# The first stage of a two-layer graph kernel, unrolled and put in a new order

## The chip, the cores and the metric

The kernel runs on one core of a Trainium2 chip. The metric is the time of one execution on the device in microseconds (us); the median of several executions is compared. TensorE is called PE below, VectorE DVE, ScalarE ACT, GpSimd POOL and SyncE, which only issues transfers here, SP.

## The reference, cut to what matters

Two graph layers run over 4096 nodes with 128 features each and a dense 4096 x 4096 matrix `adj` in which some 0.4% of the entries and the diagonal are not zero.

```python
# first layer; node_adj = edge_adj = adj, and the diagonal is taken out first
node_support = node_adj_norm @ h                       # "neighbour sums"
hp = (node_adj > 0).astype(hW.dtype) @ hW              # for each of 3 heads
hm = (node_adj < 0).astype(hW.dtype) @ hW
e_plus  = leaky_relu(concatenate([hp, hm], 1) @ a)     # "scores"
e_minus = leaky_relu(concatenate([hm, hp], 1) @ a)
att = where(edge_adj > 0, e_plus, NEG_INF); att = where(edge_adj < 0, e_minus, att)
edge_support = softmax(att, 1) * edge_adj @ hW         # summed over the heads
x1 = layernorm(x + de * gru(node_support, h) + dn * gru(edge_support, h))
# second layer
out = layernorm(x1 + relu(normalised(adj + I) @ (x1 @ W.T)))
```

## The kernel before, in words

The program has three stages: `score_phase` (neighbour sums and scores), `attention_phase` (softmax and the weighted sums), and `update_phase` (the two GRU cells, then the second layer). Each engine has its instruction list written out by hand, and semaphores order the engines among each other. The change touches the first stage and one wait of the third.

**The first stage.** The columns of the transposed `adj` are worked in 8 chunks of 512 (`CHUNK`); a chunk is a sum over 32 tiles of 128 rows, and 4 tiles make a group (`GROUP`, 1 MB of `adj`), so there are 8 groups to a chunk and 64 in all. In this text n is the number of a group from 0 to 63, g = n % 8 its place in the chunk, and c its chunk. For each group

- SP loads `adj_t` (L176), in a ring of 4 buffers (`RING`);
- ACT rounds it to `high` (L213) and takes `signs` of it (L214), each in a ring of 4;
- DVE takes the remainder `low` = `adj_t` - `high` (L322) and the mask `negative` from `signs` (L325), each in 2 buffers, and only the second reports `parts_ready`;
- PE waits for `parts_ready` (L390) and does 12 matmuls into `ps_sums` (L395 to L397: x_high with high and with low, x_low with high) and then 8 small ones of 32 columns of weights into `ps_masks` (L405); the last one reports `group_done`, which frees the group's buffers for ACT and DVE.

Between the groups DVE does the work that finishes the chunk before, in its place in the list: at g = 1 `diag_scores` (two operations, L283), at g = 2 `mask_sums` (L289), at g = 3 `neighbour_sums` (L292, L296), and at g = 6 `final_scores` (four operations, L303 to L313). PE does two more matmuls for `ps_diag` at the head of a chunk (L386) and the score sums after the masks of g = 2 (L378, L379). ACT copies those out at g = 5 (L196), and at g = 7 waits for `final_scores` before it stores the results (L198). All engines have a loop from the second or fourth chunk on.

**Ahead of the first group** SP issues the small weights, `x_cols` (x transposed, 2 MB), `x_rows` (2 MB) and the first four groups of `adj`. PE makes `u` from `x_cols` (32 small fp32 matmuls, L368), ACT and DVE split `x_rows` into `x_high` and `x_low` (L227, L259), and DVE splits `u` into bf16 parts (L263 to L273). PE starts the first group when all that is done.

**The third stage** begins with two GRU cells over 8 chunks. ACT rounds the inputs of chunk 0 and the weights (L1471, L1475), then, in its list, the inputs of chunk 1 (L1498), and only then takes the gates of chunk 0 from PSUM (L1482). DVE makes `w_low` (L1598), for which PE waits; before, DVE first waits for `x_rows`, which is first read two chunks later (L1627).

Of the kernel before, what the change touches and what calls it, by code (L numbers as in the profile page):

```python
# [8 lines left out]
F32 = mybir.dt.float32  # L9
F32R = mybir.dt.float32r  # L10
BF16 = mybir.dt.bfloat16
# [4 lines left out]
P = 128  # L16
# [61 lines left out]
def score_phase(nc, io, dram, x_high, x_low, flag):  # L78

    with ExitStack() as stack:
        sbuf, psum, semaphore = memory(nc, stack)
        RING = 4
        x_rows = sbuf("p0_x_rows", [P, TILES, H])
# [10 lines left out]
        adj_t = sbuf("p0_adj_t", [P, RING, GROUP, CHUNK])  # L100
# [3 lines left out]
        negative = sbuf("p0_negative", [P, 2, GROUP, CHUNK], BF16)  # L104
# [20 lines left out]
        in_x = semaphore("p0_in_x")  # L125
        in_x_rows = semaphore("p0_in_x_rows")
        in_adj = [semaphore(f"p0_in_adj{i}") for i in range(RING)]
# [12 lines left out]
        parts_ready = semaphore("p0_parts_ready")  # L140
        group_done = semaphore("p0_group_done")
# [18 lines left out]
        @block.sync  # L160
        def _(sync):
            sync.dma_start(w[:], io["w_t"]).then_inc(in_w, 16)
            sync.dma_start(a[:], io["a"]).then_inc(in_w, 16)
            sync.dma_start(select[:], io["select"]).then_inc(in_w, 16)
            sync.dma_start(select_diag[:], io["select_diag"]).then_inc(in_w, 16)
            sync.dma_start(limit[:], io["limit"]).then_inc(in_w, 16)
            sync.dma_start(x_cols[:], io["x_cols"]).then_inc(in_x, 16)
            sync.dma_start(x_rows[:], io["x"].rearrange("(t p) h -> p t h", p=P)).then_inc(in_x_rows, 16)

            def load_chunk(c):  # L170

                for g in range(GROUPS):
                    slot = g % RING

                    wait(sync, parts_ready, GROUPS * c + g - RING + 1)
                    sync.dma_start(  # L176
                        adj_t[:, slot],
                        io["adj_c"][bass.ds(c, 1), g].rearrange("c p k r -> p (c k) r")).then_inc(in_adj[slot], 16)

            load_chunk(0)  # L180
            with sync.Fori(1, CHUNKS) as c:
                load_chunk(c)

            sync.wait_ge(flag_ready, 1)

        @block.scalar
        def _(act):
            def load_diag(c, half):

                act.dma_start(diag[:, half], io["diag_row"][:, bass.ds(c * CHUNK, CHUNK)]  # L190
                              .broadcast_to([P, CHUNK])).then_inc(in_diag[half], 16)
# [6 lines left out]
            def store(c, half, last):  # L198
                act.wait_ge(sums_ready, c + 1)
                act.dma_start(dram["sums"][:, bass.ds(c * CHUNK, CHUNK)], sums[:, half]) \  # L200
                   .then_inc(out_sums[half], 16)
                act.wait_ge(scores_ready, c + 1)
                act.dma_start(dram["scores"][:, bass.ds(c * CHUNK, CHUNK)], scores[:, half]) \
                   .then_inc(out_scores[half], 16)
                if not last:
                    load_diag(c + 2, half)

            def chunk(c, half, former, last):
                for g in range(GROUPS):
                    slot, n = g % RING, GROUPS * c + g  # L210
                    act.wait_ge(in_adj[slot], 16 * (GROUPS // RING * c + g // RING + 1))
                    wait(act, group_done, n - RING + 1)
                    nc.scalar.copy(high[:, slot], adj_t[:, slot]).then_inc(high_ready, 1)  # L213
                    nc.scalar.activation(signs[:, slot], adj_t[:, slot], ACT.Sign).then_inc(signs_ready, 1)  # L214
                    if former and g == 5:
                        raw_scores(c - 1, 1 - half)
                    if former and g == 7:
                        store(c - 1, 1 - half, last)

            load_diag(0, 0)  # L220
# [3 lines left out]
            act.wait_ge(in_x_rows, 16)  # L224
            for q in range(QUARTERS):
                part = slice(q * TILES // QUARTERS, (q + 1) * TILES // QUARTERS)
                nc.scalar.copy(x_high[:, part], x_rows[:, part]).then_inc(x_high_ready, 1)  # L227
            chunk(0, 0, False, False)
            chunk(1, 1, True, False)
            chunk(2, 0, True, False)  # L230
            chunk(3, 1, True, False)
            with act.Fori(2, CHUNKS // 2 - 1) as i:
                chunk(2 * i, 0, True, False)
                chunk(2 * i + 1, 1, True, False)
            chunk(CHUNKS - 2, 0, True, False)
            chunk(CHUNKS - 1, 1, True, True)
            raw_scores(CHUNKS - 1, 1)
            store(CHUNKS - 1, 1, True)
# [5 lines left out]
        def _(dve):  # L244
# [11 lines left out]
            for q in range(QUARTERS):  # L256
# [5 lines left out]
            dve.wait_ge(u_summed, 1)  # L262
            nc.vector.tensor_copy(u[:], ps_setup[:, 0:TILES * SCORES]  # L263
                                  .rearrange("p (t s) -> p t s", s=SCORES)).then_inc(u_step, 1)
            dve.wait_ge(u_step, 1)
            source = u[:]
            for s in range(SPLITS):
# [1708 lines left out]
```

## Time and profile before

| | |
|---|---|
| median of 3 executions | 1510.1 us (1509.02 to 1510.18) |
| the profiled execution | 1508.47 us |
| its span, first to last instruction | 1506.6 us |
| mean granted clock of PE | 0.963 |
| PE / DVE / ACT / POOL busy | 90% / 87% / 73% / 34% of the span |

The profiled execution is 1.9 us longer than its span and 1.6 us below the median of the timed ones. The first stage reaches from the start to about 300 us, the second to about 1165 us, and the third from there to the end. The busy shares are means over these stages.

### The profile page before, as it was taken

To read this page: it belongs to the slowest core of one execution; us is meant where nothing else is said; L and a number is where in the kernel's file an instruction comes from. 1 tells how busy PE (TensorE), PEld (TensorE's weight loads), DVE (VectorE), ACT (ScalarE), POOL (GpSimd) and SP (SyncE) were. 2 spreads that over 40 slices of the span, in tenths; PEclk is the share of its full clock that TensorE was granted. 3 is DMA by queue.
4 is the path that set the end of the run, shared out by engine and by line. 5 is a ranking of instruction groups with operands and counts; after the bars stand their busy time and mean duration, and the time that the engine had idled before them with its cause. 6 is when DMAs were issued, how large, how long until landed. Compare 5 with 4: busy or idle time off the path is not lost. (4 is left out here: it accounts for less than half of the span.)

```text
span 1506.6 us, 19201 instructions
## 1 busy us (share of the span) xinstructions
PE 1351.4 (90%) x6272; PEld 934.8 (62%) x6272; DVE 1310.6 (87%) x1235; ACT 1105.3 (73%) x1058; POOL 512.7 (34%) x340
## 2 busy tenths in 40 slices
PE   6999999728999999999999999999997486599997
PEld 5655555414666666666666666666665365478886
DVE  4888888745999999999999999999996389978896
ACT  5988899447887887887878878878674365656774
POOL 0000000013555556556556556456554044020100
PEclk9999999958999999999999999999999799899999
DMA  8777777292555555555555555554231533489994
GB/s 299 266 274 269 278 263 273 98 354 75 176 174 167 175 168 158 185 168 163 177 164 173 173 158 186 169 163 132 91 91 51 186 105 128 169 311 353 358 370 168
DMA packets 71891, 295.93 MB, mean 196 GB/s; under 512 B 8812, under 2 KB 14444, under 8 KB 53916
## 3 DMA queue, kind: packets, MB, share of 16 engines
q1 hardware_dynamic: 68108, 288.41, 56.8%
q10 hardware_dynamic: 3696, 6.46, 1.2%
q8 instruction: 43, 0.70, 0.2%
q14 instruction: 44, 0.36, 0.1%
HBM read 288.38 MB, written 6.46 MB: 196 GB/s over the span
## 5 line engine op out<-in xcount | busy, mean ns | idle before, releaser
L693 POOL TENSOR_TENSOR p_weighted_low<-p_weighted,p_weighted_high 128x640 fp32r<-128x640 f32 x256 | 406.5, 1588 | 364.4 <-ACT p_weighted_high L799 364.4
L799 ACT CAST p_weighted_high<-p_weighted 128x1536 fp32r<-128x1536 f32 x256 | 378.4, 1478 | 157.1 <-DVE p_weighted L971 141.8
L971 DVE TENSOR_TENSOR p_weighted<-p_ps_look,p_adj_t 128x1536 f32<-128x1536 f32 x256 | 447.4, 1748 | 21.0 <-PE p_ps_look L1132 19.4
L979 DVE TENSOR_TENSOR p_weighted_low<-p_weighted,p_weighted_high 128x896 fp32r<-128x896 f32 x256 | 337.4, 1318 | 0.5 <-ACT p_weighted_high L799 0.5
L1143 PE MATMUL p_ps_gathered<-p_weighted_high,x_high 128*128 128x512 f32 x768 | 242.4, 417 | 0.0
L1143 PE MATMUL p_ps_gathered<-p_weighted_low,x_high 128*128 128x512 f32 x768 | 226.5, 396 | 0.9 <-POOL p_weighted_low L693 0.5
L1143 PE MATMUL p_ps_gathered<-p_weighted_high,x_low 128*128 128x512 f32 x768 | 227.2, 397 | 0.0
L322 DVE TENSOR_TENSOR p_low<-p_adj_t,p_high 128x2048 fp32r<-128x2048 f32 x64 | 146.4, 2287 | 34.8 <-PE p_ps_masks L405 32.2
L1143 PEld LDWEIGHTS p_ps_gathered<-p_weighted_high,x_high 128*128 128x128 f32 x768 | 134.2, 188 | 60.7 <-issue 29.3
L1143 PEld LDWEIGHTS p_ps_gathered<-p_weighted_low,x_high 128*128 128x128 f32 x768 | 144.6, 188 | 38.1 <-DVE p_weighted_low L979 1.5
L1143 PEld LDWEIGHTS p_ps_gathered<-p_weighted_high,x_low 128*128 128x128 f32 x768 | 144.8, 188 | 34.0
L1586 DVE TENSOR_TENSOR p_low<-p_adj_t,p_high 128x2048 fp32r<-128x2048 f32 x64 | 144.2, 2287 | 23.8 <-ACT p_high L1555 23.6
L1132 PE MATMUL p_ps_look<-p_chosen,p_table 32*128 32x512 f32 x768 | 129.1, 497 | 17.3 <-DVE p_weighted L971 16.2
L686 POOL TENSOR_TENSOR p_adj_t<-p_adj_t,p_off_diag 128x128 f32<-128x128 f32 x32 | 26.8, 858 | 334.0 <-DMA p_adj_t<-in_adj_c 334.0
L784 ACT ACTIVATE p_mask<-p_adj_t 128x1024 fp32r<-128x1024 f32 x128 | 134.2, 1056 | 8.1 <-POOL p_adj_t L686 5.4
L1555 ACT CAST p_high<-p_adj_t 128x2048 fp32r<-128x2048 f32 x63 | 119.0, 1912 | 26.8 <-DMA p_adj_t<-in_adj_c 26.7
L213 ACT CAST p_high<-p_adj_t 128x2048 fp32r<-128x2048 f32 x64 | 121.5, 1899 | 23.3 <-DVE p_scores L306 17.4
L789 ACT ACTIVATE p_stage<-p_stage 128x1024 f32<-128x1024 f32 x128 | 135.2, 1056 | 0.0
L214 ACT ACTIVATE p_signs<-p_adj_t 128x2048 bf16<-128x2048 f32 x64 | 122.1, 1908 | 0.0
L1839 PE MATMUL p_gate<-p_high,p_scaled_high 128*128 128x512 f32 x256 | 103.1, 403 | 19.4 <-DVE p_scaled_low L1700 10.8
L395 PE MATMUL p_ps_sums<-p_high,x_high 128*128 128x512 f32 x256 | 109.0, 426 | 12.4 <-DVE p_negative L325 12.4
L1132 PEld LDWEIGHTS p_ps_look<-p_chosen,p_table 32*128 32x128 f32 x768 | 48.3, 182 | 104.1 <-DVE p_weighted L971 75.0
(147 smaller groups left out, 1816.9 us busy)
## 6 DMA issues: line engine op xcount, KB each, us to landing
p_adj_t<-in_adj_c SPq DMA_DIRECT2D x138, 1024.0 KB, 5.2
p_stage<-in_adj SPq DMA_DIRECT2D x128, 512.0 KB, 3.8
p_adj_t<-in_adj_c SPq DMA_DIRECT2D x108, 512.0 KB, 3.6
p_diag<-in_diag_row ACTq DMA_DIRECT2D x8, 256.0 KB, 4.1
p_x_cols<-in_x_cols SPq DMA_DIRECT2D x1, 2048.0 KB, 7.8
neighbour_sums<-p_sums ACTq DMA_DIRECT2D x8, 256.0 KB, 3.7
edge_support<-p_support_t ACTq DMA_DIRECT2D x8, 256.0 KB, 2.4
p_inputs<-neighbour_sums SPq DMA_DIRECT2D x8, 256.0 KB, 2.9
```

The costliest lines, as they stand in the source:

```text
L213: nc.scalar.copy(high[:, slot], adj_t[:, slot]).then_inc(high_ready, 1)
L214: nc.scalar.activation(signs[:, slot], adj_t[:, slot], ACT.Sign).then_inc(signs_ready, 1)
L322: nc.vector.tensor_tensor(low[:, g % 2], adj_t[:, slot], high[:, slot].bitcast(F32), ALU.subtract)
L693: nc.gpsimd.tensor_tensor(columns(weighted_low, m)[:, 0:POOL_COLUMNS], columns(weighted, m)[:, 0:POOL_COLUMNS], columns(weighted_high, m)[ ...
L784: nc.scalar.activation(mask[:, i % MASKS], adj_t[:, i % ADJ], ACT.Sign).then_inc(masked, 1)
L789: nc.scalar.activation(stage[:, r % 2], stage[:, r % 2], ACT.Copy, accum_out=row_parts[:, part, t:t + 1]).then_inc(rows_summed, 1)
L799: nc.scalar.copy(weighted_high[:, m % LEAD], weighted[:, m % WEIGHTED]).then_inc(high_ready, 1)
L971: nc.vector.tensor_tensor(weighted[:, m % WEIGHTED], ps_look[:], adj_t[:, i % ADJ, k].unsqueeze(1).broadcast_to([P, HEADS, CHUNK]), ALU.mu ...
L979: nc.vector.tensor_tensor(columns(weighted_low, m)[:, POOL_COLUMNS:], columns(weighted, m)[:, POOL_COLUMNS:], columns(weighted_high, m)[:, ...
L1132: last = nc.tensor.matmul(ps_look[:, h], table[rows, t * P:(t + 1) * P], chosen[rows, c % 2], start=True, stop=True)
L1143: return nc.tensor.matmul(ps_gathered[h][:], x[:, t, :], of[:, slot, h], start=first and t == 0, stop=final and t == LAST)
L1586: nc.vector.tensor_tensor(low[:, slot], adj_t[:, slot], high[:, slot].bitcast(F32), ALU.subtract).then_inc(low_ready, 1)
```

## The change

In the first stage all loops are written out. `adj_t` gets 6 buffers. `parts_ready` becomes `low_ready` and `negative_ready`, and `group_done` becomes `group_summed` and `group_masked`: PE sums group n as soon as `low` of n is there, and does the masks of group n-1 behind the sums of group n. `negative` keeps 2 buffers. The chunk's finishing work on DVE keeps its places behind `negative`; PE's score sums go from g = 2 to g = 3. ACT stores the neighbour sums at g = 6, and the scores two groups into the next chunk, where nothing is waited for. Ahead of the first group, ACT issues the small weights, SP starts with `x_cols` in two halves, then the first group of `adj`, then `x_rows` in two halves; `u` is made and split in two halves, and the roundings of `x` lie between the first two groups. In the third stage the wait for `x_rows` goes behind the cells of chunk 1. Semaphores of a branch of the second stage that is not taken here share those of the other branch.

```diff
+        ADJ = 6
+        NEGATIVES = 2
-        adj_t = sbuf("p0_adj_t", [P, RING, GROUP, CHUNK])
+        adj_t = sbuf("p0_adj_t", [P, ADJ, GROUP, CHUNK])
...
+            def load_adj(n):
+                c, g = divmod(n, GROUPS)
+                if n >= ADJ:
+                    sync.wait_ge(low_ready, n - ADJ + 1)
+                    sync.wait_ge(signs_ready, n - ADJ + 1)
+                sync.dma_start(adj_t[:, n % ADJ], io["adj_c"][c, g]).then_inc(in_adj[n % ADJ], 16)
+            for i in range(2):
+                sync.dma_start(x_cols[:, i * N // 2:(i + 1) * N // 2], io["x_cols"][:, i * N // 2:(i + 1) * N // 2]) \
+                    .then_inc(in_x[i], 16)
+            load_adj(0)
...
+            def round_adj(n):
+                act.wait_ge(in_adj[n % ADJ], 16 * (n // ADJ + 1))
+                if n >= RING:
+                    act.wait_ge(group_summed, n - RING + 1)
+                nc.scalar.copy(high[:, n % RING], adj_t[:, n % ADJ]).then_inc(high_ready, 1)
+            def find_signs(n):
+                if n >= RING:
+                    act.wait_ge(group_masked, n - RING + 1)
+                nc.scalar.activation(signs[:, n % RING], adj_t[:, n % ADJ], ACT.Sign).then_inc(signs_ready, 1)
...
+            round_adj(0)
+            round_x(0)
+            round_x(1)
+            find_signs(0)
+            round_adj(1)
+            round_x(2)
+            round_x(3)
+            find_signs(1)
...
+            def rest_of_adj(n):
+                dve.wait_ge(high_ready, n + 1)
+                if n >= 2:
+                    dve.wait_ge(group_summed, n - 1)
+                nc.vector.tensor_tensor(low[:, n % 2], adj_t[:, n % ADJ], high[:, n % RING].bitcast(F32),
+                                        ALU.subtract).then_inc(low_ready, 1)
+            def find_negative(n):
+                dve.wait_ge(signs_ready, n + 1)
+                if n >= NEGATIVES:
+                    dve.wait_ge(group_masked, n - NEGATIVES + 1)
+                nc.vector.tensor_scalar(negative[:, n % NEGATIVES], signs[:, n % RING], 0.0, None, ALU.is_lt) \
+                  .then_inc(negative_ready, 1)
+            split_u(0)
+            rest_of_adj(0)
+            rest_of_x(0)
+            rest_of_x(1)
+            find_negative(0)
+            rest_of_adj(1)
+            split_u(1)
+            rest_of_x(2)
+            rest_of_x(3)
+            find_negative(1)
...
+            sum_u(0)
+            pe.wait_ge(in_x[1], 16)
+            sum_diag(0)
+            sum_group(0)
+            sum_u(1)
+            pe.wait_ge(u_ready, 1)
+            for n in range(1, LAST_TURN):
+                c, g = divmod(n, GROUPS)
+                if g == 0:
+                    sum_diag(c)
+                sum_group(n)
+                if n == TILES // GROUP // 2 + 1:
+                    pe.wait_ge(u_ready, 2)
+                sum_masks(n - 1)
+                if c and g == 3:
+                    score_sum(c - 1, (c - 1) % 2)
+            sum_masks(LAST_TURN - 1)
...
-            dve.wait_ge(in_x_rows, 16)
             dve.wait_ge(w_high_ready, 1)
             nc.vector.tensor_tensor(w_low[:], w[:], w_high[:].bitcast(F32), ALU.subtract) \
               .then_inc(w_low_ready, 1)
...
             cells(1, 1, True, False, False)
+            dve.wait_ge(in_x_rows, 16)
```

**Place 1, DVE, groups 5 to 7 of a chunk.** In the list before, the rows at the end of g = 5, then g = 6 with the finishing scores behind it, then g = 7:

```order
L322 TENSOR_TENSOR p0_low<-p0_adj_t,p0_high 128x2048 [waits p0_group_done,p0_high_ready]
L325 TENSOR_SCALAR p0_negative<-p0_signs 128x2048 [waits p0_signs_ready]
L303 TENSOR_TENSOR p0_most<-p0_most,p0_raw 1x512 [waits p0_raw_ready]
L306 SCALAR_TENSOR_TENSOR p0_scores<-p0_raw 6x512
L310 SCALAR_TENSOR_TENSOR p0_apart<-p0_scores 3x512 [waits p0_scores_ready]
L313 TENSOR_TENSOR p0_most<-p0_most,p0_apart 3x512 [waits p0_apart_ready]
L322 TENSOR_TENSOR p0_low<-p0_adj_t,p0_high 128x2048 [waits p0_group_done,p0_high_ready]
L325 TENSOR_SCALAR p0_negative<-p0_signs 128x2048 [waits p0_signs_ready]
```

The same place of the changed list:

```order
L338 TENSOR_TENSOR p0_low<-p0_adj_t,p0_high 128x2048 [waits p0_group_summed,p0_high_ready]
L345 TENSOR_SCALAR p0_negative<-p0_signs 128x2048 [waits p0_group_masked,p0_signs_ready]
L322 TENSOR_TENSOR p0_most<-p0_most,p0_raw 1x512 [waits p0_raw_ready]
L325 SCALAR_TENSOR_TENSOR p0_scores<-p0_raw 6x512
L329 SCALAR_TENSOR_TENSOR p0_apart<-p0_scores 3x512 [waits p0_scores_ready]
L332 TENSOR_TENSOR p0_most<-p0_most,p0_apart 3x512 [waits p0_apart_ready]
L338 TENSOR_TENSOR p0_low<-p0_adj_t,p0_high 128x2048 [waits p0_group_summed,p0_high_ready]
L345 TENSOR_SCALAR p0_negative<-p0_signs 128x2048 [waits p0_group_masked,p0_signs_ready]
```

The order of the operations is the same; the wait for PE that stood at `low` for both buffers now stands at each of the two, and `negative` has one of its own.

**Place 2, PE, the seam between two groups.** Before, the last two sums of a group, its masks, and the first sum of the next group:

```order
L396 MATMUL p0_ps_sums0<-p0_low,x_high 128x512
L397 MATMUL p0_ps_sums0<-p0_high,x_low 128x512
L405 MATMUL p0_ps_masks0<-p0_negative,p0_u_parts 32x512
L405 MATMUL p0_ps_masks0<-p0_signs,p0_u_parts 32x512
L405 MATMUL p0_ps_masks0<-p0_negative,p0_u_parts 32x512
L405 MATMUL p0_ps_masks0<-p0_signs,p0_u_parts 32x512
L405 MATMUL p0_ps_masks0<-p0_negative,p0_u_parts 32x512
L405 MATMUL p0_ps_masks0<-p0_signs,p0_u_parts 32x512
L405 MATMUL p0_ps_masks0<-p0_negative,p0_u_parts 32x512
L405 MATMUL p0_ps_masks0<-p0_signs,p0_u_parts 32x512
L395 MATMUL p0_ps_sums0<-p0_high,x_high 128x512 [waits p0_parts_ready]
```

The same place of the changed list; the masks here are those of the group before the one whose sums stand above them:

```order
L426 MATMUL p0_ps_sums0<-p0_low,x_high 128x512
L440 MATMUL p0_ps_masks0<-p0_negative,p0_u_parts 32x512 [waits p0_negative_ready]
L440 MATMUL p0_ps_masks0<-p0_signs,p0_u_parts 32x512
L440 MATMUL p0_ps_masks0<-p0_negative,p0_u_parts 32x512
L440 MATMUL p0_ps_masks0<-p0_signs,p0_u_parts 32x512
L440 MATMUL p0_ps_masks0<-p0_negative,p0_u_parts 32x512
L440 MATMUL p0_ps_masks0<-p0_signs,p0_u_parts 32x512
L440 MATMUL p0_ps_masks0<-p0_negative,p0_u_parts 32x512
L440 MATMUL p0_ps_masks0<-p0_signs,p0_u_parts 32x512
L424 MATMUL p0_ps_sums0<-p0_high,x_high 128x512 [waits p0_low_ready,p0_x_low_ready]
```

The matmuls are the same in number and size; the sums now wait for `low` alone, and the masks have a wait of their own.

**Place 3, DVE, the head of the third stage.** Before:

```order
L1577 TENSOR_TENSOR p2_inputs_low<-p2_inputs,p2_inputs_high 128x1536 [waits p2_inputs_high_ready]
L1591 TENSOR_TENSOR p2_bias_sum<-p2_bias_in,p2_bias_state 128x6 [waits p2_in_const]
L1592 TENSOR_SCALAR p2_bias_state_half<-p2_bias_state 128x6
L1594 TENSOR_SCALAR p2_bias_half<-p2_bias_sum 128x6 [waits p2_bias_step]
L1598 TENSOR_TENSOR p2_w_low<-p2_w,p2_w_high 128x1536 [waits p2_w_high_ready,p2_in_x_rows]
```

In the changed list:

```order
L1626 TENSOR_TENSOR p2_inputs_low<-p2_inputs,p2_inputs_high 128x1536 [waits p2_inputs_high_ready]
L1640 TENSOR_TENSOR p2_bias_sum<-p2_bias_in,p2_bias_state 128x6 [waits p2_in_const]
L1641 TENSOR_SCALAR p2_bias_state_half<-p2_bias_state 128x6
L1643 TENSOR_SCALAR p2_bias_half<-p2_bias_sum 128x6 [waits p2_bias_step]
L1646 TENSOR_TENSOR p2_w_low<-p2_w,p2_w_high 128x1536 [waits p2_w_high_ready]
```

Only the wait for `p2_in_x_rows` is gone from `w_low`.

## Rows read from the trace of the kernel before

**Rows 1.** Windows: start:end, length, busy of PE, PEld, DVE, ACT, POOL, clock, DMA

```profile
33.00:266.00 233.00, 223.05 (x1184) 135.54 (x1183) 199.45 (x170) 209.23 (x121) 0.00 (x0) 1.00 0.77 272
```

**Rows 2.** Waits from 62 to 288 us: total, times, longest

```profile
PE p_ps_sums L395 <- DVE p_negative L325: 11.6, 7, 1.7
ACT p_high L213 <- DVE p_scores L306: 17.4, 5, 3.7
```

**Rows 3.** Timeline of PE, one group: start, duration, engine, line

```profile
213.59 0.50 PE L395 MATMUL p_ps_sums<-p_high,x_high 128*128 128x512 f32 x1
...
216.59 0.39 PE L405 MATMUL p_ps_masks<-p_negative,p_u_parts 128*32 128x512 bf16 x1
...
216.82 0.38 PE L405 MATMUL p_ps_masks<-p_signs,p_u_parts 128*32 128x512 bf16 x1
...
217.13 0.50 PE L395 MATMUL p_ps_sums<-p_high,x_high 128*128 128x512 f32 x1
```

**Rows 4.** Timeline of PE, the rest of that chunk and the next

```profile
222.40 0.50 PE L395 MATMUL p_ps_sums<-p_high,x_high 128*128 128x512 f32 x1 [1.66 <-DVE p_negative L325]
...
225.93 1.07 PE L386 MATMUL p_ps_diag<-p_x_cols,p_wa_placed 128*64 x2
...
237.55 1.05 PE L378 MATMUL p_ps_scores<-p_terms,p_select 128*33 128x512 f32 x2
...
239.50 0.50 PE L395 MATMUL p_ps_sums<-p_high,x_high 128*128 128x512 f32 x1
```

**Rows 5.** Timeline of DVE, the same stretch

```profile
213.79 2.29 DVE L322 TENSOR_TENSOR p_low<-p_adj_t,p_high 128x2048 fp32r<-128x2048 f32 x1 [0.64 <-PE p_ps_masks L405]
216.00 0.69 DVE L325 TENSOR_SCALAR p_negative<-p_signs 128x2048 bf16<-128x2048 bf16 x1
216.72 0.68 DVE L303 TENSOR_TENSOR p_most<-p_most,p_raw 1x512 f32<-1x512 f32 x1
...
219.47 2.27 DVE L322 TENSOR_TENSOR p_low<-p_adj_t,p_high 128x2048 fp32r<-128x2048 f32 x1
221.67 0.67 DVE L325 TENSOR_SCALAR p_negative<-p_signs 128x2048 bf16<-128x2048 bf16 x1
222.27 2.27 DVE L322 TENSOR_TENSOR p_low<-p_adj_t,p_high 128x2048 fp32r<-128x2048 f32 x1
...
228.94 1.36 DVE L283 SCALAR_TENSOR_TENSOR p_diag_terms<-p_diag,p_ps_diag 6x512 f32<-6x512 f32 x2
...
233.60 0.69 DVE L289 COPY p_terms<-p_ps_masks 128x512 f32<-128x512 f32 x1
```

**Rows 6.** Timeline of ACT, the copy that the finishing scores read

```profile
207.59 0.56 ACT L196 COPY p_raw<-p_ps_scores 33x512 f32<-33x512 f32 x1
```

**Rows 7.** Timeline of the start: u, x_high, the first three groups

```profile
11.32 13.82 PE L368 MATMUL p_ps_setup<-p_wa,p_x_cols 128*128 128x6 f32 x64 [4.05 <-DMA p_x_cols<-in_x_cols]
...
18.45 3.88 ACT L227 CAST x_high<-p_x_rows 128x1024 fp32r<-128x1024 f32 x4 [10.97 <-DMA p_x_rows<-in_x]
...
30.12 0.79 PE L395 MATMUL p_ps_sums<-p_high,x_high 128*128 128x512 f32 x1 [0.79 <-DVE p_negative L325]
...
36.36 0.50 PE L395 MATMUL p_ps_sums<-p_high,x_high 128*128 128x512 f32 x1
...
39.90 0.50 PE L395 MATMUL p_ps_sums<-p_high,x_high 128*128 128x512 f32 x1
```

**Rows 8.** Windows of the start (columns as in Rows 1)

```profile
4.00:26.00 22.00, 15.25 (x70) 15.08 (x70) 5.63 (x9) 7.71 (x8) 0.00 (x0) 1.00 1.03 365
```

**Rows 9.** Timeline of the head of the third stage, ACT and DVE

```profile
1176.41 1.47 ACT L1475 CAST p_w_high<-p_w 128x1536 fp32r<-128x1536 f32 x1 [1.65 <-DMA p_row_parts<-row_parts]
...
1185.10 1.76 DVE L1598 TENSOR_TENSOR p_w_low<-p_w,p_w_high 128x1536 fp32r<-128x1536 f32 x1 [8.26 <-DMA p_x_rows<-in_x]
...
1187.18 1.47 ACT L1471 CAST p_inputs_high<-p_inputs 128x1536 fp32r<-128x1536 f32 x1 [9.30 <-DMA p_inputs<-in_x_cols]
...
1192.75 0.69 ACT L1482 ACTIVATE p_reset<-p_gate,p_bias_half 128x512 f32<-128x512 f32 x1 [4.10 <-PE p_gate L1775]
```

More of the change, by code:

```diff
@@ L161, in _ @@
         def _(sync):
[L162 to L182, printed above, removed]
+            def load_adj(n):
[8 more added lines that the diff above has]
+            load_adj(0)
+            for i in range(2):
+                sync.dma_start(x_rows[:, PIECES[i]],
+                               io["x"].rearrange("(t p) h -> p t h", p=P)[:, PIECES[i]]).then_inc(in_x_rows[i], 16)
+            for n in range(1, LAST_TURN):
+                load_adj(n)
             sync.wait_ge(flag_ready, 1)
@@ L205, in store, with store_scores @@
                 if not last:
                     load_diag(c + 2, half)
[L208 to L218, printed above, removed]
+            def store_scores(c, half):
+                act.wait_ge(scores_ready, c + 1)
+                act.dma_start(dram["scores"][:, c * CHUNK:(c + 1) * CHUNK], scores[:, half]) \
+                   .then_inc(out_scores[half], 16)
@@ L220, in _ @@
+            act.dma_start(limit[:], io["limit"]).then_inc(in_w, 16)
             load_diag(0, 0)
@@ L223, in _ @@
             nc.scalar.copy(wa[:], ps_setup[:, 0:SCORES]).then_inc(wa_ready, 1)
[L224 to L236, printed above, removed]
+            round_adj(0)
[6 more added lines that the diff above has]
+            find_signs(1)
+            for n in range(2, LAST_TURN):
+                c, g = divmod(n, GROUPS)
+                round_adj(n)
+                find_signs(n)
+                if c >= 2 and g == 1:
+                    store_scores(c - 2, c % 2)
+                if c and g == 5:
+                    raw_scores(c - 1, (c - 1) % 2)
+                if c and g == 6:
+                    store_sums(c - 1, (c - 1) % 2, c == CHUNKS - 1)
+            store_scores(CHUNKS - 2, 0)
             raw_scores(CHUNKS - 1, 1)
-            store(CHUNKS - 1, 1, True)
+            store_sums(CHUNKS - 1, 1, True)
+            store_scores(CHUNKS - 1, 1)
             for half in range(2):
@@ new lines, in sum_masks @@
+            def sum_masks(n):
+                c, g = divmod(n, GROUPS)
+                if g == 0:
+                    wait(pe, terms_ready, c - 1)
+                pe.wait_ge(negative_ready, n + 1)
+                for k in range(GROUP):
+                    t = g * GROUP + k
+                    first, final = t < 2, t >= TILES - 2
+                    for kind, mask in ((NEG, negative[:, n % NEGATIVES, k, :]), (SIGNED, signs[:, n % RING, k, :])):
+                        at = kind + t % 2 * ODD
+                        last = nc.tensor.matmul(ps_masks[c % 2][at:at + BAND, :], u_parts[:, t, :], mask,
+                                                start=first, stop=final)
+                last.then_inc(group_masked, 1)
```

210 lines of the change are left out of this document (101 added, 109 removed).

## The prediction

> **What bounds the kernel now.** The change touches the first stage and the head of the third, so I read those and leave the second alone. First the windows of the first stage: PE is busy for 223.05 of 233 us, DVE for 199.45, ACT for 209.23, and the 16 DMA engines for 0.77 [rows 1]. PE is the bound, and there are some 10 us in which it stands still. The list of waits says for what: PE waited seven times, 11.6 us in all, for DVE's `negative`, once in each chunk from the second to the last; ACT's own longest entry, 17.4 us for the scores, stands in no chain that PE waits for [rows 2]. The timelines of one chunk then give the beat. Let T be the start of a group's first sum on PE. The first mask starts 216.59 - 213.59 = 3.00 later and the next group 217.13 - 213.59 = 3.54 later [rows 3]. The two matmuls for `ps_diag` add 1.07 and the score sums 239.50 - 237.55 = 1.95 [rows 4]. A chunk is thus 8 x 3.54 + 1.07 + 1.95 = 31.3 without a stall. The stall is one: the group at 222.40 comes 2.04 after the last masks where 0.31 is usual (216.82 to 217.13), so 1.73 late [rows 3, 4].
>
> **Why DVE is late there.** DVE's `low` starts 213.79 - 213.59 = 0.20 after T, held by the masks of the group before [rows 3, 5]; `negative` starts 2.21 after `low`, the next `low` 0.60 after `negative` (221.67 to 222.27), and `low` lasts 2.29; some 0.06 pass from the end of a DVE operation to the start of PE (221.67 + 0.67 against 222.40) [rows 4, 5]. In a plain group both parts are done 0.20 + 2.21 + 0.69 + 0.06 = 3.16 after T, 0.38 before PE wants them. The finishing scores lengthen the step from `negative` to the next `low` from 0.60 to 219.47 - 216.00 = 3.47, so by 2.87 [rows 5]. Of that the slack of 0.38 and the idle 0.64 ahead of the following `low` hide 1.0, and 1.8 is left: the stall of 1.73.
>
> **The first stage after the change, group by group.** `negative` of group n has two buffers, so it waits for the masks of n-2. These now run behind the sums of n-1, at the end of PE's turn n-1; `negative` of n therefore starts no sooner than 0.20 after T(n), the same lag as `low` had. Behind it in DVE's list stand the finishing work and `low` of n+1, for which the sums of n+1 wait. So T(n+1) is at least T(n) + 0.20 + 0.60 + X + 2.29 + 0.06 = T(n) + 3.15 + X, X being the finishing work behind `negative`. `low` itself is free earlier, but `negative` holds DVE in front of the finishing work, and the idle time that hid 0.64 of it now lies ahead of `negative`, where it hides nothing. By cases:
> - g = 1, X = 1.28 (two operations in 1.36, less an overlap of 0.08): T(n+1) = T(n) + 4.43, a stall of 0.89. Before, the `ps_diag` matmuls of g = 0 covered this; now `negative` of g = 1 waits for PE's turn of g = 0 to end, those matmuls included, and nothing is covered.
> - g = 2, X = 0.72 (one operation of 0.69 [rows 5]): DVE comes late out of the stall, so the masks are long done, and `negative` starts 0.08 before the end of `low`, 0.14 before T. That leaves -0.14 + 0.60 + 0.72 + 2.35 = 3.53: no stall.
> - g = 3, X = 1.32 (two such operations): 4.47, inside a turn of 3.54 + 1.95 = 5.49 with the score sums.
> - g = 6, X = 2.87: 6.02 against 3.54, a stall of 2.48. The next groups recover.
>
> So 0.89 + 2.48 = 3.37 a chunk where 1.73 was; seven chunks have a predecessor to finish: 7 x 1.64 = **+11.5**. Bounds: -12.1 if no stall were left (7 x 1.73), and +17 if each of the two stalls were 0.4 longer by late raw scores or `signs`. I take +11.5, since every length in it is a row.
>
> An engine that could take `low` ahead of a waiting `negative` would void this sum. The row: the copy that the finishing scores read ended at 208.15 [rows 6], yet DVE stood idle for 0.64 before 213.79 and took the first of them at 216.72, in its place of the list [rows 5]. The Trainium skill says the same of every case (TensorE: Matmul & The Clock Gate, the section on the array as 16 sub-arrays): VectorE's queue is strictly first in, first out. With a queue that let `low` pass, the term would be -12.1.
>
> What ACT gains costs nothing and brings nothing: its wait of 17.4 in all goes, but ACT, busy for 209.23 of 233 us beside that wait [rows 1], was not what PE waited for [rows 2]. Its queue holds the rounding of n+1 behind `signs` of n, which now waits for the masks of n-4, done at the end of turn n-3; two turns, 7.1 us, lie between that and the `low` that needs it, and two ACT operations of about 1.9 fit in (1536 columns take 1.47 [rows 9], these have 2048). The six buffers let loads start earlier; DMA is busy for 0.77 [rows 1] and is no bound. Unrolling removes branches for which the timelines show no gap at PE. The last group's masks now follow the last sums: 3.54 - 3.00 = **+0.5**.
>
> **The start.** Before, `u` runs from 11.32 to 25.14, `x_rows` lands at 18.45, the first group starts at 30.12 and the third at 39.90 [rows 7]. The DMA engines are full from 4 to 26 us, 365 GB/s [rows 8], so the order of the bytes decides, not when they are issued: `x_cols` by about 11.3 as before, the first group of `adj` 2.9 later (1 MB at 365), the halves of `x_rows` 3.6 each (half of 18.45 - 11.3): 17.8 and 21.4, the second group of `adj` 24.3. PE can make the first half of `u` meanwhile, and starts the first sums when ACT and DVE have split the first quarter of x, at 17.8 + 1.0 + 1.2 = 20, ten us sooner than before. But `low` of the second group comes at 24.3 + 1.9 + 2.3 = 28.5, and behind it DVE waits for the second half of `u`. PE's first sums last from 20 to 25.5 (the first group's turn took 36.36 - 30.12 = 6.2 with its masks, against 3.54 later), and the half of 13.8 behind them to 32.4, or to 29 at twice the pace. Then come on DVE the splitting (at most the 30.12 - 25.14 - 2.29 - 0.69 = 2.0 that the whole took, at least half of it), two quarters of x at 1.2, `negative` and `low`, 2.9 together: the third group starts between 35.3 and 39.7, against 39.90. From there all is as above. I take the middle, a little nearer the late end, because PE ran its first group slowly: **-2.5**, bounds 0 and -4.6.
>
> SP's list now starts with `x_cols`, as the five small transfers ahead of it go to ACT's queue. The Trainium skill (DMA: Bandwidth & Descriptors, Issuing engines are not separate DMA queues) says that transfers of all issuing engines run on the same 16 engines and that issuing on several only saves the issue time; full engines [rows 8] agree. Had each queue its own, the term would be better by the issue of those five.
>
> **The third stage.** `w_low` started at 1185.10, when `x_rows` had landed; the rounded weights were there at 1176.41 + 1.47 = 1177.88. PE's first gates came 1192.75 - 1186.86 = 5.9 after the end of `w_low`, so now at 1177.88 + 1.76 + 5.9 = 1185.5. But ACT rounds the inputs of chunk 1 first, and these land behind `x_rows`, at 1187.18: it takes the gates at 1188.65 instead of 1192.75 [rows 9]. The stall of 8.26 becomes a wait of ACT for the transfer, and 4.1 of 7.2 stay: **-4.1**, bounds 0 (if the state that POOL wants is late next, or PE, idle between, loses its clock) and -4.3. `x_rows`, needed two chunks on, is long there. The cells are a chain, so what is gained at its head moves the rest.
>
> **Sum.** 11.5 + 0.5 - 2.5 - 4.1 = +5.4 on the profiled 1508.5: 1513.9. The median of the shown runs is 1.6 above that execution: 1510.1 + 5.4 = **1515.5 us**, 0.36% slower. About 0.2%, 3 us, can be told from no change.
>
> **Rivals.**
> - *The masks behind the sums free PE*, as they would with a third `negative`: the term is -12.1, and the time 1510.1 - 12.1 + 0.5 - 2.5 - 4.1 = 1491.9. For it: PE's sums need `low` alone. Against: two buffers, and DVE in order. It decides if `negative` of n can start before the turn n-1 ends. 8%; a half of it (only the 0.89 gone, 1509.3) another 5%.
> - *The ends pay for the middle*: the start at -4.6 and the third stage at -7.2 (the second inputs landing sooner too) give 11.5 + 0.5 - 11.8 = +0.2, 1510.3. 12%.
> - *PE's clock falls* in the waits of 2.5: the next turn takes 6.2 instead of 3.54, as the first one of all did [rows 7], 2.7 a chunk, +19: 1534. Against: the granted clock of the stage is 1.00, its idle times of 1.66 included [rows 1, 4]. 5%.
> - The forecast with its own bounds, 1511.5 to 1521: 70%.
>
> **Range and chances.** The forecast's bounds, and on the low side the cases near no change: 1508 to 1520 holds 8 in 10. Faster by over 0.2% gets 8% and a part of the half case, 0.12; within 0.2% the ends that pay and the low end of the forecast, 0.20; slower 0.68.
>
> **What would show it.** In the page after, PE's idle time at the sums should be put down to `low` (not `negative`), about 23 us in 14 waits, of 2.4 and 0.8; DVE should wait for the masks at `negative`, 0.6 each in plain groups. The first stage ends some 9 us later, and ACT's wait for scores is gone. At the head of the third stage `w_low` follows `w_high`, and the gates follow the inputs of chunk 1. If PE's waits are shorter than 1 us and end early in the chunk, the step on `negative` is wrong; if the third group starts before 35, the start is.

## The result, and the profile after

The changed kernel takes 1530.1 us (median of 4 executions, 1527.99 to 1534.37) against 1510.1 for the kernel before: a ratio of 1.0133, 95% interval 1.0107 to 1.0159, where 1.0036 was forecast. The direction was right, the size was not: the time lies 10 above the upper end of the range. The profiled execution took 1530.02, its span is 1528.2, 21.6 longer than before.

Where the 21.6 arose is found by setting single operations of the two timelines beside each other. The third group starts at 42.61, before at 39.90 [rows 7]: +2.7. The first stage ends (DVE's copy of the flag) at 317.53 instead of 299.48, so 15.3 more are lost behind the third group. These are the two rows of the flag, the kernel before first:

```profile
299.48 0.15 DVE L355 CAST flag<-p_ps_setup 1x1 int32<-1x1 f32 x1 [0.28 <-PE p_ps_setup L418]
...
317.53 0.15 DVE L384 CAST flag<-p_ps_setup 1x1 int32<-1x1 f32 x1 [0.28 <-PE p_ps_setup L465]
```

The window of the middle (start:end, length, busy of PE, PEld, DVE, ACT, POOL, clock, DMA) is to be held against [rows 1]:

```profile
33.00:266.00 233.00, 213.63 (x1131) 131.30 (x1131) 190.95 (x167) 197.37 (x113) 0.00 (x0) 0.99 0.74 257
```

PE is busy for 9.4 us less in the same stretch. The waits from 62 to 288 us (total, times, longest), against [rows 2]:

```profile
DVE p_negative L345 <- PE p_ps_masks L440: 38.6, 33, 2.8
...
PE p_ps_sums L424 <- DVE p_low L338: 20.8, 13, 2.4
```

This stretch ends ahead of the changed kernel's last long wait, before the matmul at 305.97; with it PE waits 23.2 us for `low`, in 14 waits, where it waited 11.6 for `negative`, in seven waits, the last of which ends at 288.34. DVE waits for the masks at `negative`, as the prediction said. ACT no longer waits for DVE's `scores`. PE's timeline shows the two waits of a chunk, 34.66 us from one long one to the next (94.94 to 129.60), and what follows one of them:

```profile
94.94 0.50 PE L424 MATMUL p_ps_sums<-p_high,x_high 128*128 128x512 f32 x1 [2.39 <-DVE p_low L338]
...
129.60 0.51 PE L424 MATMUL p_ps_sums<-p_high,x_high 128*128 128x512 f32 x1 [2.40 <-DVE p_low L338]
...
142.20 0.50 PE L424 MATMUL p_ps_sums<-p_high,x_high 128*128 128x512 f32 x1 [0.92 <-DVE p_low L338]
...
164.30 0.51 PE L424 MATMUL p_ps_sums<-p_high,x_high 128*128 128x512 f32 x1 [2.39 <-DVE p_low L338]
165.10 0.39 PE L424 MATMUL p_ps_sums<-p_high,x_high 128*128 128x512 f32 x1
166.08 0.63 PE L424 MATMUL p_ps_sums<-p_high,x_high 128*128 128x512 f32 x1
167.36 0.63 PE L424 MATMUL p_ps_sums<-p_high,x_high 128*128 128x512 f32 x1
...
178.38 0.51 PE L424 MATMUL p_ps_sums<-p_high,x_high 128*128 128x512 f32 x1 [0.92 <-DVE p_low L338]
```

From the long wait to the short one pass 142.20 - 129.60 = 12.60, but 178.38 - 164.30 = 14.08 in the next chunk, because the matmuls behind 164.30 go over to 0.63 each. The granted clock says why (windows, same columns):

```profile
160.00:164.00 4.00, 1.91 (x14) 0.87 (x12) 3.93 (x4) 4.00 (x3) 0.00 (x0) 1.00 0.61 237
164.00:168.00 4.00, 3.70 (x11) 2.97 (x12) 3.05 (x3) 4.00 (x3) 0.00 (x0) 0.68 0.67 225
168.00:172.00 4.00, 4.00 (x19) 1.85 (x19) 2.11 (x2) 2.68 (x3) 0.00 (x0) 0.89 0.81 303
...
268.00:272.00 4.00, 2.21 (x8) 1.84 (x9) 4.00 (x3) 4.00 (x4) 0.00 (x0) 0.91 0.35 95
272.00:276.00 4.00, 4.00 (x16) 1.54 (x16) 1.48 (x3) 2.65 (x2) 0.00 (x0) 0.67 1.02 389
```

In part of these windows PE ran at the lower of its two levels, 1.2 GHz. It happened behind two of the seven long waits and cost 1.5 each.

DVE's list shows the waiting `negative` in front of the finishing scores, and `low` behind them:

```profile
123.80 0.70 DVE L345 TENSOR_SCALAR p_negative<-p_signs 128x2048 bf16<-128x2048 bf16 x1 [0.63 <-PE p_ps_masks L440]
124.53 0.68 DVE L322 TENSOR_TENSOR p_most<-p_most,p_raw 1x512 f32<-1x512 f32 x1
...
127.28 2.27 DVE L338 TENSOR_TENSOR p_low<-p_adj_t,p_high 128x2048 fp32r<-128x2048 f32 x1
```

At the start, the rows that answer to [rows 7] (issue of the last small weight, PE's first matmuls, u, the first groups):

```profile
2.91 0.79 ACTq L226 DMA_DIRECT2D p_limit<-in_limit  x1
...
12.62 1.44 PE L391 MATMUL p_ps_setup<-p_a,p_w 128*128 128x2 f32 x6 [12.62 <-DMA p_limit<-in_limit]
14.59 6.99 PE L396 MATMUL p_ps_setup<-p_wa,p_x_cols 128*128 128x6 f32 x32 [0.53 <-DVE p_wa_placed L268]
26.62 0.80 PE L424 MATMUL p_ps_sums<-p_high,x_high 128*128 128x512 f32 x1 [3.14 <-DVE x_low L273]
...
42.61 0.47 PE L424 MATMUL p_ps_sums<-p_high,x_high 128*128 128x512 f32 x1 [1.87 <-DVE p_low L338]
```

The five small transfers share one semaphore. It is complete 9.7 us after the last of them, 0.1 KB, is issued, and everything of the start hangs on it: weights, `u`, its splitting, and in DVE's list behind that the first `low`. Before, it was complete at 5.84:

```profile
5.84 1.44 PE L362 MATMUL p_ps_setup<-p_a,p_w 128*128 128x2 f32 x6 [5.84 <-DMA p_limit<-in_limit]
```

What the DMA engines did meanwhile in the changed kernel shows in the packets between 6.2 and 8.1 us (for each queue: packets, MB, share of the 16 engines; q1 is SP's queue, q10 ACT's):

```profile
DMA packets 196, 0.80 MB, mean 419 GB/s; under 512 B 99, under 2 KB 99, under 8 KB 99
...
q1 hardware_dynamic: 98, 0.79, 98.6%
q10 hardware_dynamic: 98, 0.00, 2.9%
```

The two queues sent as many packets each, though those of SP's queue were of 8 KB and those of ACT's of 24 bytes. On 16 engines 98 packets in 1.9 us are one in 0.31 us for each engine. By the trace the five small transfers have 481 packets, 30 for each engine, so at this pace they need 9.3 us (an estimate), near the 9.7 measured.

The head of the third stage went as forecast. `w_low` follows `w_high`, and the gates follow the inputs of chunk 1:

```profile
1199.14 1.76 DVE L1646 TENSOR_TENSOR p_w_low<-p_w,p_w_high 128x1536 fp32r<-128x1536 f32 x1 [1.13 <-ACT p_w_high L1524]
...
1207.99 1.48 ACT L1520 CAST p_inputs_high<-p_inputs 128x1536 fp32r<-128x1536 f32 x1 [8.89 <-DMA p_inputs<-in_x_cols]
1209.38 0.68 ACT L1531 ACTIVATE p_reset<-p_gate,p_bias_half 128x512 f32<-128x512 f32 x1
```

The gates start 1.39 behind that rounding, before 5.57 behind it [rows 9]: 4.2 saved. In this execution two stretches whose code is unchanged were longer too: the second stage by 2.3 (867.49 instead of 865.20 from the flag to the last `support_t`) and the second layer by 5.6 (below).

### The profile page after: what moved, and what is told of

Same layout as the page of the kernel before. It is cut to its first block and busy times, and to the rows that moved or that the text cites. A ratio compares the mean times of both kernels' runs of the same rounds, so it can differ in the third digit from the quotient of the medians.

```text
span 1528.2 us, 19055 instructions
## 1 busy us (share of the span) xinstructions
PE 1360.2 (89%) x6272; PEld 937.4 (61%) x6272; DVE 1313.4 (86%) x1241; ACT 1108.1 (73%) x1058; POOL 514.9 (34%) x340
```

## The experiments

Each kernel was measured beside the kernel before on the same chip; the median of before was 1510.1 in the first four experiments, 1509.0 in the next four and 1509.3 in the last three.

### A third buffer of `negative`

```diff
-        ADJ = 6
-        NEGATIVES = 2
+        ADJ = 5
+        NEGATIVES = 3
```

> The changed kernel with three buffers of `negative` instead of two and, to make room, five of `adj_t` instead of six. Theory (the two buffers make the stalls): `negative` of n then waits for the masks of n-3, which are long done. Of the two stalls of a chunk, 0.92 and 2.39 in the trace of the changed kernel, the first goes and the second shrinks to 0.70: `low` of g = 6 may start 0.24 before the turn of g = 5, and 2.21 + 0.60 + 2.87 + 2.35 behind it make 7.79 after that turn's start, where two turns of 3.54 make 7.08. So 7 x (3.31 - 0.70) = 18.3 go, and with the stalls the two falls of PE's clock in the first stage, some 3.4: the first stage, which ended at 317.5, ends near 296, and the time is 1530.1 - 21.7 = 1508. The third group stays at 42.6. If the 2.3 lost in the second stage and the 5.6 lost in the second layer, whose code is unchanged, are chance or come from the late first stage, they go too: 1500. Rival (the unrolled lists or the order of the loads make the first stage slow, the buffers do not): it ends above 310 and the time stays over 1522.

Measured: 1504.0, ratio 0.9953 (0.9934 to 0.9971), between the two times expected. The first stage ends at 294.40, 23.1 sooner than in the changed kernel, without a fall of the clock in its middle; the waits that are left are one of 0.49 to 0.51 in each of seven chunks. The stalls come of the two buffers; the rival would have kept the stage above 310.

### The masks in their own turn

```diff
                 sum_group(n)
-                if n == TILES // GROUP // 2 + 1:
+                if n == TILES // GROUP // 2:
                     pe.wait_ge(u_ready, 2)
-                sum_masks(n - 1)
+                sum_masks(n)
...
-            sum_masks(LAST_TURN - 1)
```

(`sum_masks(0)` goes ahead of the loop.)

> The changed kernel with one thing undone: PE does the masks of group n behind the sums of group n, not of n+1; two buffers of `negative`, six of `adj_t`. Theory: `negative` of n then waits for masks that end before turn n-1 begins, so it holds nothing up; `low` of n+1 is late by the same 0.70 at g = 7 as with a third buffer, and the tail of 0.5 goes: first stage ends near 295, time 1530.1 - 21.7 - 0.5 = 1508, or 1500 if the losses of the second stage and of the second layer go with it. A second theory (not the wait of `negative` but the separate signals for `low` and the finishing work's place make the stalls): the 2.4 at g = 7 stays, 7 x 2.4 = 17 and the falls of the clock with it, and only the 0.9 at g = 2 goes, time near 1524.

Measured: 1503.6, ratio 0.9951 (0.9933 to 0.9970); the first stage ends at 293.87. Two buffers are enough if PE does not put the masks off, so it is the pair, masks a group late and only two buffers, that costs 23.7 (317.53 - 293.87), the falls of the clock among it. What is left of the change is a gain in the middle: behind the third group this kernel needs 293.87 - 42.47 = 251.4 where the kernel before took 299.48 - 39.90 = 259.6. Its wait at the finishing scores is 0.5 a chunk instead of 1.66, which makes 7 x 1.16 = 8.1 of the 8.2.

### The small weights first

```diff
+            sync.dma_start(w[:], io["w_t"]).then_inc(in_w, 16)
...
+            sync.dma_start(limit[:], io["limit"]).then_inc(in_w, 16)
             for i in range(2):
                 sync.dma_start(x_cols[:, i * N // 2:(i + 1) * N // 2], io["x_cols"][:, i * N // 2:(i + 1) * N // 2]) \
...
-            act.dma_start(w[:], io["w_t"]).then_inc(in_w, 16)
...
-            act.dma_start(limit[:], io["limit"]).then_inc(in_w, 16)
```

> The changed kernel with the five small weights issued by SP ahead of `x_cols` again, not by ACT. Theory (they land late, at 12.62 instead of 5.84, because they share full DMA engines with `x_cols`, and u waits for them): u starts near 11.3 instead of 14.6, the first group 3.3 sooner than 26.62, the third group near 39.3 instead of 42.61, and the time is 3.3 lower: 1526.8. Rival (`low` of the first group stands behind the splitting of u in DVE's list, and the rows of x land late, so the start is bound elsewhere): third group above 41.6, time within 1 of 1530. Nothing else moves: the stalls of 0.9 and 2.4 a chunk stay.

Its timeline:

```profile
2.77 0.57 SPq L174 DMA_DIRECT2D p_limit<-in_limit  x1
...
6.00 1.44 PE L391 MATMUL p_ps_setup<-p_a,p_w 128*128 128x2 f32 x6 [6.00 <-DMA p_limit<-in_limit]
9.07 6.96 PE L396 MATMUL p_ps_setup<-p_wa,p_x_cols 128*128 128x6 f32 x32 [1.62 <-DMA p_x_cols<-in_x_cols]
...
37.13 0.76 PE L424 MATMUL p_ps_sums<-p_high,x_high 128*128 128x512 f32 x1 [1.89 <-DVE p_low L338]
```

Issued at almost the same times, the five are complete 3.2 after the last issue instead of 9.7. The third group starts 5.5 sooner, where 3.3 was expected: `u` now starts with the first half of `x_cols`, at 9.07 and not near 11.3. Measured: 1520.6, ratio 1.0075 (1.0047 to 1.0102). The profiled execution shows only 1.1 of that at the end of its first stage (316.47): PE's clock fell behind four of the seven long waits, two more than in the changed kernel, and in the third group. Its second stage took 863.5 and its second layer 168.0, both shorter than in the first profile of the changed kernel, so the 9.5 between the two medians is not the start alone.

### The wait of the third stage alone

The kernel before, with one line moved:

```diff
-            dve.wait_ge(in_x_rows, 16)
             dve.wait_ge(w_high_ready, 1)
...
             cells(1, 1, True, False, False)
+            dve.wait_ge(in_x_rows, 16)
```

> The kernel before with one part of the change alone: the wait for `x_rows` of the third stage behind the cells of chunk 1. Theory: `w_low` follows `w_high`, the head of the stage is 4.1 shorter, as the offset between the two traces shows (4.0), nothing later takes it back, and the time is 1510.1 - 4.0 = 1506.1, ratio 0.9973. Rival (the cells are a chain, but the second layer waits for loads whose time is set otherwise, so that the gain is lost there, as 5.6 were lost there in the changed kernel): the cells end 4 sooner and the time stays within 1.5 of 1510.

Measured: 1503.8, ratio 0.9960 (0.9940 to 0.9980), 3 to 9 us less; the forecast's 4.1 lies inside. From the last `support_t` to the first copy of the second layer it takes 160.03 (1164.05 to 1324.08), where before took 163.19 (1164.68 to 1327.87): 3.2 come through the chain of the cells.

### The changed kernel again

> The changed kernel once more, unedited, on the chip of the next three. Its terms as far as traces show them: stalls +11.6, start +2.7, two falls of the clock +3.0, tail +0.5, third stage -3.2 to -4.1, so some +14 on 1510.1: 1524. Its profile had 7.9 more, 2.3 in the second stage and 5.6 in the second layer, whose code is unchanged. Theory (chance): in the six profiles so far the eight copies of the second layer take 167.2 to 174.8 from first to last, whatever the kernel, and the changed one was the longest; then this median is 1522 to 1526. Rival (the loss belongs to the change): the median is 1528 to 1532 again, and the eight copies take 173 or more.

Measured: 1527.9, ratio 1.0129 (1.0113 to 1.0146). The first stage again ends at 317.53, with two falls; the second stage took 866.6, the second layer 171.8. The median fell between the theory and the rival, so it decides nothing; the profiles further down do more.

### Both repairs together

The edits of the second and third experiment in one kernel.

> Masks in their own turn and the five small weights ahead of `x_cols` on SP, the two edits together. Theory (the two losses are apart): the third group starts at 37.1 as with the small weights first alone, the stalls are 0.5 a chunk as with the masks in their own turn alone, no fall of the clock in the middle: first stage ends 5.4 sooner than the 293.87 of that kernel, near 288.5, and the median is 1503.6 - 5.4 = 1498. Rival (the gain at the start is lost to the clock, as four falls at 1.5 took 5.9 where the small weights alone were moved): a fall at 37 as there, 1.5, and further ones: 1501 or more.

Measured: 1497.0, ratio 0.9924 (0.9909 to 0.9938). The first stage ends at 288.83, 5.0 sooner than with the masks alone, and no fall of the clock follows. The two losses are apart, and the start of the change is worth 39.90 - 37.46 = 2.4 once its small weights come first.

### The wait filled

```diff
+                if c and g == 7:
+                    for k in range(8):
+                        nc.tensor.matmul(ps_setup[:, 0:CHUNK], x_high[:, k, :],
+                                         x_high[:, 0:GROUP, :].rearrange("p t h -> p (t h)"), start=True, stop=True)
                 sum_group(n)
```

> The changed kernel with 8 more matmuls of PE, 128x512, ahead of the sums of g = 7 in the chunks with a predecessor; they read x_high alone, and their result in the setup bank is not used. 8 x 0.25 = 2.0 of the 2.39 in which PE waits there is then work. Theory (PE's clock falls because of that wait): no fall in the first stage where the changed kernel had two and the one with the small weights first four, each 1.5; the stall stays at 2.39 between the sums, so the first stage ends 3 to 6 sooner than in the changed kernel run beside it. Rival (the clock falls for another reason, such as what DVE or the transfers do then): falls stay, and the time is the same or longer.

Its timeline in the chunk that is shown above at 129.60:

```profile
128.94 2.11 PE L458 MATMUL p_ps_setup<-x_high 128*128 128x512 f32 x8
131.41 0.50 PE L424 MATMUL p_ps_sums<-p_high,x_high 128*128 128x512 f32 x1 [0.35 <-DVE p_low L338]
```

The window of the middle:

```profile
60.00:300.00 240.00, 231.40 (x1211) 140.52 (x1210) 199.65 (x172) 204.73 (x118) 0.00 (x0) 1.00 0.70 242
```

`low` is as late as before (2.11 of filling, 0.35 of waiting), but the clock stays at 1.00. At its start PE was at the lower clock once more, until 46.3, so chunk 1 began 1.9 later than in the changed kernel beside it (the wait of 0.92 at 74.64, not 72.79); from there to the end of the stage it takes 316.27 - 74.64 = 241.63 instead of 317.53 - 72.79 = 244.74, 3.1 less: two falls of 1.5. Median 1522.2, ratio 1.0092 (1.0070 to 1.0113), 5.7 below the changed kernel beside it.

### The scores ahead of `negative`

```diff
                 rest_of_adj(n)
+                if c and g == 6:
+                    final_scores(c - 1, (c - 1) % 2, (c - 1) // 2)
                 find_negative(n)
...
-                    if g == 6:
-                        final_scores(d, half, i)
```

> The changed kernel with the finishing scores of g = 6 ahead of `negative` of that group in DVE's list, not behind it. Theory (`negative` waits for PE and holds the finishing work up): the scores now fill the wait: `low` of g = 6 ends 3.09 after the turn before began, the scores 2.87 later, 2.34 after the group's own T, `negative` 0.60, `low` of g = 7 and the step to PE 2.35: T + 5.29 instead of 6.02, so the stall is 1.75 instead of 2.48 (measured 2.39). 7 x 0.7 = 4.9 less. On the clock: in the kernel before seven waits of 1.66 brought no fall in two profiles, waits of 2.39 brought six falls in fourteen; if the length of the wait decides, the falls go too, 3.0 to 5.9 more: 8 to 10 below the changed kernel beside it. Rival (the place of the scores does not matter, DVE's work is the same): the stall stays near 2.4.

Its list of waits from 62 to 288 us:

```profile
PE p_ps_sums L424 <- DVE p_low L338: 16.4, 13, 1.7
```

Its window of the middle:

```profile
60.00:300.00 240.00, 221.96 (x1180) 133.89 (x1173) 203.82 (x178) 202.77 (x117) 0.00 (x0) 1.00 0.70 239
```

The long waits are 1.65 (1.75 expected), all seven, and no fall follows one. The first stage ends at 309.33, 8.2 sooner; the median is 1517.1, ratio 1.0051 (1.0037 to 1.0065), 10.8 below the changed kernel beside it. The same DVE work in another place of the list: the place is what counts.

### The scores split

Both repairs, and the last two operations of the finishing scores behind g = 7:

```diff
                     if g == 6:
                         final_scores(d, half, i)
+                    if g == 7:
+                        far_scores(d, half)
```

> The kernel with both repairs (masks in their own turn, small weights first) and the finishing scores split: their first two operations stay behind `negative` of g = 6, the last two go behind `negative` of g = 7. Theory (DVE falls behind by the finishing work of one turn, which the buffers and its 0.7 a turn of idle time take in up to some 2.4): the work of one turn is then 1.43 instead of 2.87, and the wait of 0.51 that PE had in six chunks goes: first stage 3 sooner than 288.83, near 285.8, median 1497.0 - 3.1 = 1494. Rival (the 0.51 comes of the sum of DVE's work in the chunk, not of its place): the wait moves to g = 0 or 1 and the time stays within 1 of 1497.

Measured: 1492.4, ratio 0.9886 (0.9863 to 0.9909), faster than both kernels. The first stage ends at 285.70, and between 62 and 288 us no wait of PE for `low` is left. The waits that went were 3.5 us in all: 0.49 to 0.51 in each of seven chunks, not in six as the theory has it.

### One more profile of each

> The kernel before, unedited, for one more profile of its second layer. From the first to the last of its eight copies of the second layer it took 169.1, and 167.2 with the wait of the third stage moved; the changed kernel took 174.8 and 171.8, its variants 168.0 to 174.4. Theory (chance): this one lies anywhere from 167 to 175, so no loss of the second layer belongs to the change. Rival (the change costs some 3 there): 167 to 169.5.

> The changed kernel, unedited, for a third profile. Theory (falls of the clock follow waits of 2.39 now and then): 8 of 21 such waits were followed by one so far, so 1 to 4 of seven here, each 1.5. Second layer: 168 to 175 if chance, above 171 if the loss belongs to the change.

The first and the last of the eight copies of the second layer, of the kernel before in this profile:

```profile
1329.97 0.59 ACT L1530 COPY p_gathered<-p_gate 128x512 f32<-128x512 f32 x1 [7.32 <-PE p_gate L1848]
...
1501.26 0.59 ACT L1530 COPY p_gathered<-p_gate 128x512 f32<-128x512 f32 x1 [8.57 <-PE p_gate L1848]
```

The same of the changed kernel, in its first profile:

```profile
1343.82 0.59 ACT L1579 COPY p_gathered<-p_gate 128x512 f32<-128x512 f32 x1 [7.60 <-PE p_gate L1897]
...
1518.58 0.58 ACT L1579 COPY p_gathered<-p_gate 128x512 f32<-128x512 f32 x1 [8.88 <-PE p_gate L1897]
```

The kernel before took 171.3 this time, in an execution of 1512.7 (169.1 in its first profile); the changed kernel 174.8, 171.8 and, in its third profile, 170.1. That third execution, of 1522.5, had its first stage end at 317.56 with two falls behind the seven long waits, and its second stage took 863.6.

Where the second stage of the changed kernel is longer, it is so in its opening: from the fifth `p_weighted` of DVE to the last `support_t`, five profiles (three of the changed kernel, two of the one before) take 795.9 to 796.3 alike. In the opening PE is at its lower clock for a time that differs. These are the windows of some 67 us behind the flag, for the changed kernel in its first and its third profile and for the kernel before in its first (columns as above; the granted clock is 0.51, 0.62 and 0.60):

```profile
317.53:385.00 67.47, 33.23 (x92) 16.33 (x92) 28.02 (x30) 36.35 (x41) 9.88 (x10) 0.51 0.60 213
...
317.56:385.00 67.44, 32.17 (x107) 16.89 (x108) 31.18 (x32) 39.37 (x43) 11.38 (x11) 0.62 0.61 217
...
299.48:367.00 67.52, 31.46 (x99) 16.77 (x100) 29.48 (x31) 37.55 (x42) 10.59 (x11) 0.60 0.60 216
```

No run changes that clock, so that it is the cause of the 2.3 is likely but not shown.

So the first stage repeats to 0.1, and the unchanged parts do not: much of the 5.6 and the 2.3 belongs to that one execution. Whether the changed kernel has a longer second layer on average, by a microsecond or two, these few profiles do not settle.

## Why the prediction was wrong

**The step that failed: the start.** The prediction priced the five small transfers on ACT's queue at nothing, and let `u` start when `x_cols` lands. They land at 12.62 instead of 5.84, so the term of -2.5 came out as +2.7. The rest of that step was right: with the small weights first, the third group starts at 37.13, inside the 35.3 to 39.7 that the prediction gave, and 2.8 sooner than before; on the way there the first sums start at 21.07 where 20 was forecast, and the second half of `u` ends at 30.3 where 29 to 32.4 was. Full DMA engines [rows 8] were read as a reason why the issue order decides; the same row should have warned that a small transfer on a second queue has to share full engines with the megabytes of the first. The experiment shows that the place decides, and the packets show how: 98 against 98 in the same 1.9 us, so that 24 bytes on the one queue advance no faster than 8 KB on the other. The Trainium skill's rule (DMA: Bandwidth & Descriptors, Issuing engines are not separate DMA queues), that transfers of all issuers interleave on the same 16 engines, agrees with that. The other half of that rule, that issuing on several engines only saves the issue time, was what the prediction went by, and it does not hold here: the second queue cost 5.5 us at the third group.

**The rival that came partly true: the clock.** It had 5%, priced at 2.7 behind each long wait. A fall costs 1.5, and it follows now and then: behind 10 of the 28 waits of 2.39 in the four profiles that have them, and behind none of 28 waits of 1.65 to 1.67 in four others (two of the kernel before, one with its third stage changed, one with the scores ahead of `negative`). In the changed kernel that is 3.0. Filling the wait and shortening it each took the falls away, in one profile of seven waits each, so the wait is shown to be what they depend on; why only some of the waits of 2.39 are followed by a fall is not. The evidence held against this rival, idle times of 1.66 without a fall, was from shorter waits than those that the change makes.

**The middle was right.** Waits of 0.92 and 2.39 against 0.89 and 2.48; 34.66 - 32.95 = 1.71 a chunk against 1.64, so 12.0 against 11.5. The 32.95 of the kernel before is 222.40 [rows 4] less the same row one chunk earlier:

```profile
189.45 0.51 PE L395 MATMUL p_ps_sums<-p_high,x_high 128*128 128x512 f32 x1 [1.66 <-DVE p_negative L325]
```

A third buffer and masks in their own turn each left 0.5 a chunk of the 3.31; finishing work ahead of the wait brought the long one to 1.65 and left the short one, as it should. DVE's queue, strictly first in, first out by the Trainium skill (TensorE: Matmul & The Clock Gate, the section on the array as 16 sub-arrays), behaved so here: the `low` at 127.28 had its `high` at 122.65 and its buffer free at 123.13, and still started only behind the waiting `negative` and the finishing scores.

**The third stage was right**: 4.2 at the gates against 4.1; at the second layer's first copy 3.2 in the experiment, and 4.3 between the means of three profiles of the changed kernel (159.7 from the last `support_t`) and two of before (164.0).

**The sum.** First stage: 2.7 + 12.0 + 3.0 = 17.7, and 18.05 measured; the rest, 0.35, is the tail that was priced at 0.5. Less about 4 at the third stage that makes 14 of the 19 to 20 by which the medians differ. Of the miss of 14.6, 5.2 are the start, 3.0 the clock, 0.5 the middle. Some 6 remain open. In the first profile they lie in the second stage and the second layer, whose code is the same and whose length in the changed kernel alone differs from execution to execution (863.6 to 867.5, 170.1 to 174.8); between the means of three profiles of the changed kernel and two of before these two stretches account for 0.5 and 2.0. A cause was not shown.

## What to carry to other kernels

When an operation is put a turn later, its inputs stay alive a turn longer; where the buffers don't grow with it, the producer waits, and whatever stands behind that producer in an in-order list waits too. Look first at that list: moving the work that stood there shortened the wait from 2.39 to 1.65, and splitting it over two turns took away the 0.5 that was left once the masks were back in their own turn. Where the DMA engines are full, as here, count the packets of the small transfers that everything waits for, and put them first on the queue of the large ones, not on another queue beside them; and a wait that is made longer than those of the old trace is to be priced with PE's clock as an open cost.

## What the hardware showed beyond that

- Beside 2 MB on the first queue, five small transfers of some 220 KB were complete 9.7 us after the last issue on the second queue, and 3.2 us after it ahead of the same 2 MB on the first; the issue times differed by 0.14. The two queues were served packet for packet, 98 of 24 bytes against 98 of 8 KB in 1.9 us.
- One and the same stall of 2.39 was followed by a fall of PE's clock in 10 of 28 cases, in two, four, two and two of seven in four profiles.
- The second layer's eight steps took from 167.2 to 174.8 us in thirteen profiles with the same code.
